# Deferring part of the gate statistics on VectorE, and scaling the logits one chunk later

## The diff under test

VectorE takes four of the nine pairs of gate statistics ahead of the normalisation. The other five pairs and the variance stand behind the normalisation, ahead of the low parts of chunk 0. The logits are scaled after chunk 2 instead of chunk 1, and ScalarE's sigmoid stands behind chunk 4 instead of chunk 2.

```diff
@@ ScalarE, front
-                    if both and n == 2:
+                    if both and n == 4:
                         sigmoid(i - 1)
@@ VectorE
-            def gate_stats(i, g):
-                for k in range(HALF):
+            def gate_rows(i, first, end):
+                for k in range(first, end):
                     dve.wait_ge(x2_kept, i * HALF + k + 1)
                     for t in (2 * k, 2 * k + 1):
                         nc.vector.bn_stats(st[1][:, t, :], x2t[:, t, 0:C]).then_inc(x2_stats, 1)
+
+            def gate_stats(i, g, first=0):
+                gate_rows(i, first, HALF)
                 variance(i, x2_stats, st[1], sv[1], EPS_GATE, g, 4.0).then_inc(var2_ready, 1)
@@ VectorE, front
                 if both:
-                    gate_stats(i - 1, g)
+                    gate_rows(i - 1, 0, 4)
                 for n in range(NCH):
                     cols = slice(n * CT, (n + 1) * CT)
                     dve.wait_ge(rstd_spread, i * NCH + n + 1)
...
                 for n in range(NCH):
                     cols = slice(n * CT, (n + 1) * CT)
                     kcols = slice(NT + n * CT, NT + (n + 1) * CT)
+                    if both and n == 0:
+                        gate_stats(i - 1, g, 4)
                     dve.wait_ge(qk_hi, i * NCH + n + 1)
...
-                    if both and n == 1:
+                    if both and n == 2:
                         scale_logits(i - 1)
```

## The program it belongs to

```python
x = x + conv_ref(_ln_c(x), Wq, bq, Wk, bk, Wv, bv, gamma)   # softmax over the token's row and column
t = _to_tokens(x)
# ffn_ref(_ln_t(t)):
sel = sigmoid(xt @ expert_sel.T)
sel_val, sel_idx = top_k(sel, 2)
h = relu(einsum('td,edh->teh', xt, keys))
out = einsum('teh,te,ehv->tv', h, w, values)                # w holds sel_val at sel_idx
x = _from_tokens(t + out, x)
```

## Baseline

| | |
|---|---|
| time, median of 3 runs | 1583.99 us (1582.25 to 1585.59) |
| the profiled execution | 1582.34 us, span 1580.4 us |
| busy: TensorE / VectorE / ScalarE / GpSimd | 84% / 55% / 41% / 43% |
| gate statistics, L803 | 47.8 us, 144 instructions, mean 413 ns |
| variance behind them, one image (L784 to L788) | 539.77 to 540.70 us |
| normalisation, six chunks, one image (L919) | 540.63 to 545.91 us |
| high parts of one chunk on ScalarE (L684 to L686) | 553.80 to 555.55 us |
| wait of the line scores (L531) for low parts (L949) | 52.9 us, 47 times |
| granted TensorE clock, 552 to 566 us / 570 to 575 us | 1.00 / 0.50 |

### Profiler output for the unedited kernel

The page is one execution under the profiler, slowest core; times in us unless marked ns, Lnnn a source line. Parts: engine busy times, 40 slices in busy tenths (PEclk is TensorE's granted clock), DMA queues, the critical chain, the costliest instruction groups (busy, mean ns, idle before and its releaser), DMA issues. The chain is left out here.

```text
span 1580.4 us, 28857 instructions
## 1 busy us (share of the span) xinstructions
PE 1322.9 (84%) x10004; PEld 1111.7 (70%) x10005; DVE 877.0 (55%) x2584; ACT 641.4 (41%) x1299; POOL 685.0 (43%) x674
## 2 busy tenths in 40 slices
PE   3879899989989989989989989780399789898880
PEld 3468688678768759759768768660399778787880
DVE  4504864864774764773774775553155455555452
ACT  0533443445345265155255254210255455454440
POOL 6010107207306305503602611706377777777773
PEclk9779989979989979989989988985699899999995
DMA  4996103103203012112212201612576899999976
GB/s 170 423 383 282 61 11 135 71 3 129 84 3 121 35 63 99 55 63 82 72 62 70 85 1 47 187 28 88 186 226 225 332 333 336 345 357 374 348 297 256
DMA packets 67268, 257.92 MB, mean 163 GB/s; under 512 B 15296, under 2 KB 19744, under 8 KB 61728
## 3 DMA queue, kind: packets, MB, share of 16 engines
q1 hardware_dynamic: 28464, 114.04, 21.2%
q0 software_dynamic: 31776, 123.45, 20.2%
q10 hardware_dynamic: 6912, 18.88, 3.0%
HBM read 113.51 MB, written 142.66 MB: 162 GB/s over the span
## 5 line engine op out<-in xcount | busy, mean ns | idle before, releaser
L359 POOL DMA_INDIRECT slots_dram<-x2t,slot x288 | 285.1, 990 | 536.6 <-DVE slot L885 451.3
L1141 POOL DMA_INDIRECT y_dram<-ybuf,y_to x320 | 322.5, 1008 | 117.8 <-issue 61.6
L1177 PE MATMUL bank<-three_at,hT 128*128 x640 | 172.0, 393 | 44.1 <-DVE ybuf L1274 44.0
L1274 DVE SCALAR_TENSOR_TENSOR ybuf<-bank,weight,pages_in 128x256 f32<-128x256 f32 x320 | 144.5, 480 | 77.7 <-PE bank L1177 77.6
L604 PE MATMUL bank<-PT,XT 96*128 96x96 f32 x1536 | 183.3, 274 | 0.0
L1167 PEld LDWEIGHTS bank<-xT,key 128*128 128x128 f32 x1280 | 172.1, 196 | 8.9 <-ACT xT L1206 0.2
L604 PEld LDWEIGHTS bank<-PT,XT 96*128 96x128 f32 x1536 | 177.8, 192 | 0.4
L1167 PE MATMUL bank<-xT,key 128*128 128x128 f32 x1280 | 172.7, 279 | 0.0
L1177 PEld LDWEIGHTS bank<-three_at,hT 128*128 128x128 f32 x640 | 110.8, 195 | 60.8 <-issue 50.6
L514 PE MATMUL bank<-below,ones_b 128*128 128x512 bf16 x400 | 130.2, 457 | 14.4 <-DVE QK L936 14.4
L433 PE MATMUL bank<-Z,wvT 128*128 128x384 f32 x384 | 134.7, 500 | 8.4 <-DVE X L795 6.9
(11 more groups left out here) (178 smaller groups left out, 2125.7 us busy)
## 6 DMA issues: line engine op xcount, KB each, us to landing
slots_dram<-x2t POOLq DMA_DIRECT2D x18, 2340.0 KB, 30.0
pages_in<-slots_dram SPq DMA_DIRECT2D x80, 520.0 KB, 5.5
y_in<-y_dram SPq DMA_DIRECT2D x48, 768.0 KB, 8.4
out_dram<-o_out ACTq DMA_DIRECT2D x48, 384.0 KB, 6.3
three_at<-in_x SPq DMA_DIRECT2D x4, 2304.0 KB, 8.5
X<-in_x SPq DMA_DIRECT2D x4, 2304.0 KB, 8.4
R<-rsum_row SPq DMA_DIRECT2D x8, 1152.0 KB, 7.5
y_dram<-ybuf,y_to POOLq DMA_INDIRECT x320, 5.3
```

The lines of the kernel that those rows point to most:

```text
L359: nc.gpsimd.indirect_dma_start(out=slots_d, out_offset=bass.IndirectOffsetOnAxis(ap=slot[:, t, k:k + 1], axis=0), in_=x2t[:, t, :], in_off ...
L1141: nc.gpsimd.indirect_dma_start(out=y_d, out_offset=bass.IndirectOffsetOnAxis(ap=y_to[:, u % UN:u % UN + 1], axis=0), in_=ybuf[:, u % UN, : ...
L1177: nc.tensor.matmul(bank[4 + (2 * k + h) % 4][:, 0:C], hT[:, k % XP, h, :], vals_sb[:, bass.ds(es[h], 1), :], start=True, stop=True).then_i ...
L1274: stt(ybuf[:, u % UN, :], bank[4 + u % 4][:, 0:C], weight[:, r, u % PG:u % PG + 1], pages_in[:, r, u % PG, 0:C], ALU.mult, ALU.add).then_i ...
```

## Measured

Slower: a run takes 0.92% more time than it did.

| | before | after |
|---|---|---|
| median of 8 runs | 1585.26 us (1580.58 to 1590.34) | 1599.09 us (1587.57 to 1608.06) |
| the profiled execution, span | 1580.4 us | 1598.8 us |

The changed kernel is slower: ratio 1.0092, 95% interval 1.0066 to 1.0118, which on 1585.26 us is 14.6 us (10.5 to 18.7). The page after (TensorE's busy time was 1322.9 us before, VectorE's 877.0): the busy times hardly move, the span does.

A forecast was written before the change was run, and what follows sets the result against it. The prediction took TensorE to bound the stage until the first low parts, with the scaling moving onto the path; 2.5 us in each of seven gated images sums to 17 us later, giving 1600 us, range 1592 to 1606.

The forecast's parts named there:

- Normalising sooner gains nothing: VectorE may normalise some 2.5 us sooner, but the later projections still stand behind TensorE's logits, so nothing is gained.
- the five deferred pairs fit into VectorE's idle time: On VectorE, 3.3 us of pairs plus 0.9 us of variance fill idle time; chunk 0's low parts end in time.
- The third line scores wait for the scaling: On TensorE, scores wait for scaling, now behind the second line maximum, and start near 559.9 us, three microseconds late.
- chunk 3, no longer held up by the sigmoid: Chunk 3, freed from ScalarE's sigmoid, absorbs part of the scaling delay; this relief is about 1 us per image.
- the last low parts: VectorE's last low parts of an image begin near 567.4 us instead of 564.91, 2.5 us later per image.
- The sigmoid adds to this: ScalarE's sigmoid falls between chunks 4 and 5 as chunk 5's projection ends; 2.5 us late, 1.2 if hidden.
- The sum: Seven gated images times 2.5 us is 17 us; remaining scores, maxima and exponentials all shift along.

## Afterwards

### Why the prediction was right in its range and where a step missed

The main cause of the slower time is the new place of the logits' scaling. Each image is worked in six chunks. Its third line scores (TensorE's products of queries and keys) write a bank that holds logits, so TensorE cannot go on until VectorE has scaled them; behind chunk 2 the scaling comes so late that TensorE stands idle 2.83 or 2.84 us in six of the seven images that carry a gate and 1.90 in the other, where TensorE itself was late (18.9 us in all). With the scaling alone put back behind chunk 1 the kernel took 1574.97 us against 1579.59 for the kernel before (ratio 0.9961), and with only the scaling and the sigmoid moved in the kernel before it took 1593.52 (ratio 1.0094), as slow as the whole change at 1.0092. The scaling was not moved without the sigmoid; the later sigmoid without the later scaling made the kernel faster, not slower.

- *Normalising sooner gains nothing, because the projections stand behind the logits, and the five deferred pairs fit into VectorE's idle time.* Right. Normalisation started 2.37 us sooner and then stopped 1.81 us for the fifth spread of the reciprocal deviation, which TensorE makes behind the logits; the first line scores stand 18.01 us behind GpSimd's first power both before and after.
- *The third line scores wait for the scaling and start three microseconds late; chunk 3, no longer held up by the sigmoid, wins part of it back, so the last low parts (what rounding lost of queries and keys, stored by VectorE) come 2.5 us late.* Right: 2.91 and 2.44 us in the image for which it was worked out. With the scaling put back, chunk 3's low parts followed those of chunk 2 by 2.79 us instead of 3.77, so the relief was 0.98 us.
- *The sigmoid adds to this because it falls ahead of chunk 5; without it the delay would be 1.2 us.* The step held inside the stage: with the sigmoid behind chunk 5 the last low parts were 1.47 us late instead of 2.44 where the clock stayed full. It did not carry to the end: that kernel took 1600.34 us, ratio 1.0129 (1.0093 to 1.0165), no less than the changed one with 1.0092.
- *The sum: seven times 2.5 us, with all that follows only shifting along.* This is the step that missed, by a term left out, although 1600 us was forecast and 1599.09 measured. TensorE's clock was not in the sum. In five of the seven images the granted clock fell behind the wait, and the projection of chunk 4 took 1.99 to 2.81 us instead of 1.49; in a sixth it had fallen already about 5 us before the wait began (0.57 over a stretch of 3.90 us, 1.00 in the same place in all images before), for which no run gave a reason. In these six the stage, from GpSimd's first power to the transfer of the maxima, grew by 3.2 to 4.1 us; only in the one whose clock stayed full up to the last low parts did it grow by 2.31. So the stages cost 24.27 us in the profiled execution, not 17; seven times 2.31 would be 16.2, and the other 8.1 us, by this estimate, went with the clock. Filling the wait with twelve warming matmuls took the stage to 46.72 to 46.99 us in six of seven images and 5.92 us off the sum. Why the clock fell behind an equal wait in some images and not in others stays open.

  Outside the stages 6.42 us came back, 3.47 between them and 2.95 behind the last, less 0.55 at the start. Between the stages that went with the clock: the stretch behind the image shown first took 79.31 us at a mean granted clock of 0.96 before and 76.48 us at 1.00 after, and the one of the six that became clearly longer, 80.48 to 84.14 us, had 0.97 before and 0.93 after. What gave the 2.95 us behind the last stage stays open. That the total agreed so well with the forecast is therefore partly luck, two left-out terms against each other. The measured interval, 10.5 to 18.7 us, holds the 17.

The Trainium skill, "TensorE: Matmul & The Clock Gate", section "Part 1: The HAM clock gate", says that the array runs at half or full clock and that activity, not idling, is what releases the throttle. The rows agree on the two levels, and with the wait filled no image's clock fell behind it; but activity alone does not settle it here, since the clock also stood at 0.57 over 3.90 us in which TensorE was busy throughout.

### What to carry to other kernels

Before moving an instruction later on an engine with idle time, look for who waits on its result: here 0.81 us of VectorE work moved one chunk later held TensorE for 2.84 us through the reuse of a PSUM bank, although VectorE itself had room. Work that nobody waits for soon can move into idle time, as the five pairs of statistics did without cost, but keep the step that frees a buffer ahead of the consumer that needs it. And a new wait on TensorE is priced at its length plus what the clock takes behind it, image by image, not from one image.

### What the runs showed of the hardware that was not expected

The time of one and the same kernel went with the granted clock: the eight runs of the changed kernel went from 1587.57 us at a mean clock of 0.910 to 1608.06 us at 0.896, a spread of 1.3%, where the kernel before spread 0.6%. Identical waits of 2.84 us were followed by full clock in one image and by half clock in another of the same execution.

The switch of ScalarE's function table for the sigmoid cost the load alone: 1.28 us, with the instruction before it ending 0.02 us ahead and the sigmoid starting 0.01 us behind. The Trainium skill, "ScalarE: Activation LUTs", section "What ACT_TABLE_LOAD costs", gives about 1283 ns for the load and 1380 ns for a drain with it; the load agrees, but no drain appears in these rows, and the measurement decides.
